# Expert stage of a decoder layer: layers ordered by unit, transposes between the units, turned rows twice buffered, one tile fewer, stores ahead of the token copy

## The chip, the cores and the metric

The kernel runs on one core of a Trainium2 chip. Its engines are TensorE (PE in the profile, PEld for its weight loads), VectorE (DVE), ScalarE (ACT), GpSimd (POOL) and SyncE (SP, which here only issues DMAs). Each engine works through its own instructions in order and waits for others by semaphores. The metric is the device time of one execution in microseconds (us); the median of several runs is given.

## The reference, cut to what matters

The reference is one decoder layer over 4096 tokens (64 sequences of 64) of width 128, in float32. It has three parts, each followed by a layer norm: a banded linear attention, a cross-attention of 16 heads that keeps the six largest scores of a row, and a mixture of eight experts. The change touches the code of the third part alone:

```python
x = input_features.reshape(-1, D)                      # 4096 x 128
eid = jnp.argmax(x @ centroids.T, axis=-1)             # one expert for each token
alpha = jax.nn.sigmoid(jnp.sum(x * centroids[eid], axis=-1, keepdims=True))
xn = (x - mu) * jax.lax.rsqrt(var + EPS)               # mu, var of each token
xln = xn * ln_g[eid] + ln_b[eid]
for e in range(E):                                     # E = 8, F = 512
    h = jax.nn.relu(xln @ w1[e] + b1[e])
    ffn = ffn + onehot[:, e:e + 1] * (h @ w2[e] + b2[e])
out = x + alpha * ffn
...
x = _layernorm(x + out, axis=-1)
```

## The kernel before, in words

The first two parts run as a pipeline over 16 pairs of 128-token tiles. While they run, each token is routed: its row (128 values, then gate, token number, mean and inverse deviation) is scattered to a region of its expert in DRAM, named `slots`. When all tokens are there, a table of tiles is made: for each of 40 tiles of 128 rows (`TILES`), the expert and the place of its first row. The regions are padded with rows whose token number is out of bounds; a store leaves these out. Eight experts can fill at most 39 tiles that hold a token, since 4096 tokens fill 32 tiles and each expert leaves at most one unfinished.

The expert stage works on the 40 tiles two by two; the two tiles of a pair are the units u = 0 and u = 1, and there are 20 pairs (`EPAIRS`). Each engine has a function `expert_turn(i, on, odd, expert)`, which holds that engine's share of turn i. Four stages overlap: in turn i, pair a = i is in `scale`, pair b = i - 1 in `hidden`, pair c = i - 2 in `result`, and pair d = i - 3 in `store`. The helper `pipeline` writes turns 0 to 5 out, runs turns 6 to 19 as a loop of seven rounds of two turns each, and writes turns 20 to 22 out for what is left. A round of the loop (and each turn that is written out) begins on VectorE, ScalarE and TensorE with a load of the pair's expert numbers from a table into registers (L293), from which register instructions cut single numbers. Nothing plans the order: on each engine it is the order of the source, and the waits are written out by hand (`wait_ge`, and `after` and `after_alone` for counts that may be zero or depend on the loop).

What a pair goes through:

- SyncE loads 128 rows of `slots` into `g_in` (L388), two pairs ahead, once g_norm and GpSimd's adds of the pair that lay there are done.
- `scale`: VectorE normalises the rows (`g_norm`, L942); TensorE transposes them into PSUM (L1250); VectorE multiplies and adds the expert's scale and shift on the way to SBUF (`g_ln_t`, L985). ScalarE copies the expert's first weight matrix (`w1_own`, L664). GpSimd doubles the rows (`g_two`, L523) and keeps gate and token number (`g_cols`, L524).
- `hidden`: TensorE makes four products for each unit (L1243), ScalarE adds the bias and takes the relu in four instructions (`h_t`, L686).
- `result`: TensorE accumulates four products for each unit (L1233); VectorE adds the second bias (`y_sb`, L952), applies the gate and adds the doubled row (`zz`, L967), and takes statistics (`bn_stats` L971, `bn_aggr` L979). GpSimd copies the token numbers as integers (`g_tok`, L508). That copy waits for the landing of the stores that last read this one of the two `g_tok` buffers.
- `store`: ScalarE makes the inverse deviation of the statistics by a logarithm and an exponential (L673, L675), VectorE normalises (`g_out`, L959), and GpSimd issues one indirect DMA for each unit that scatters the rows to `out` by token number (L514).

The orders that the change touches are these. On TensorE a turn is: result of both units, hidden layer of both units, both transposes. On ScalarE: inverse deviations, h_t of both units, w1_own of both units. On VectorE: g_norm, y_sb, g_out, zz, bn_stats, bn_aggr and g_ln_t, each for both units. On GpSimd: token copy of pair c, stores of pair d, then the adds of pair a. `g_ln_t` has one buffer for each unit, so VectorE writes it only when the hidden layer of the pair before has read it (L983).

Of the kernel before, what the change touches and what calls it, by code (L numbers as in the profile page):

```python
# [30 lines left out]
P = 128  # L31
BATCH, SEQ, D = 64, 64, 128
# [30 lines left out]
def build(nc, x, ctx, w_qkv, b_qkv, ln_w, ln_b, wq, bq, wk, bk, wv, bv, wo, bo,  # L63
          centroids, ffn_g, ffn_b, w1, b1, w2, b2, out, slots):
    es = ExitStack()
    with es:
# [120 lines left out]
        g_ln_t = sb("g_ln_t", [P, 2, P])  # L187
# [210 lines left out]
        def _(pool):  # L398
# [100 lines left out]
            def expert_turn(i, on, odd, expert):  # L499
                scale, hidden, result, store = on  # L500
                a, c, d = i, i - 2, i - 3
                if result:

                    after_alone(pool, (stored[odd][0], 16 * (c >> 1)),
                                      (stored[odd][1], 16 * (c >> 1)),
                                      (res_done[0], c + 1),
                                      (res_done[1], c + 1))
                    pool.tensor_copy(g_tok[:, odd, :], g_cols[:, odd, :, TOK - D]).then_inc(tok_done, 1)  # L508
                if store:
                    for u in range(2):  # L510

                        after_alone(pool, (tok_done, d + 1),
                                          (gout_done[u], d + 1))
                        pool.indirect_dma_start(out=out, out_offset=bass.IndirectOffsetOnAxis(ap=g_tok[:, 1 - odd, u:u + 1], axis=0),  # L514
                                                in_=g_out[:, 1 - odd, u, :], in_offset=None, bounds_check=TOKENS - 1,
                                                oob_is_err=False).then_inc(stored[1 - odd][u], 16)
# [16 lines left out]
        def _(act):  # L533
# [133 lines left out]
            def expert_turn(i, on, odd, expert):  # L667
                scale, hidden, result, store = on
                a, b, d = i, i - 1, i - 3
                if store:  # L670
                    for u in range(2):
# [9 lines left out]
                for u in range(2):  # L681
                    if hidden:
# [5 lines left out]
                if scale:  # L688
                    for u in range(2):
# [6 lines left out]
        def _(dve):  # L696
# [238 lines left out]
            def expert_turn(i, on, odd, expert):  # L935
# [8 lines left out]
                if result:  # L944
# [4 lines left out]
                    for u in range(2):  # L949
                        after(dve, zz_done[u], c)  # L950
                        dve.wait_ge(y_ps[u], c + 1)
                        dve.tensor_tensor(y_sb[:, u, :], (bank_v, bank_c)[u][:, 0:D],  # L952
                                          b2_sb[:, bass.ds(own[u], 1), :].rearrange("p e f -> p (e f)"),
                                          ALU.add).then_inc(y_done[u], 1)
                if store:
                    for u in range(2):
# [3 lines left out]
                                          ALU.subtract, ALU.mult).then_inc(gout_done[u], 1)  # L960
                if result:
                    for u in range(2):

                        after(dve, gout_done[u], c)
                        dve.wait_ge(res_done[u], c + 1)
                        dve.wait_ge(y_done[u], c + 1)
                        dve.scalar_tensor_tensor(out=zz[:, u, :], in0=y_sb[:, u, :], scalar=g_cols[:, odd, u, GATE - D:GATE - D + 1],  # L967
                                                 in1=g_two[:, odd, u, :], op0=ALU.mult, op1=ALU.add).then_inc(zz_done[u], 1)
                    for u in range(2):
                        after_alone(dve, (zz_done[u], c + 1))  # L970
                        dve.bn_stats(g_stats[:, u, :], zz[:, u, :]).then_inc(gbn_done[u], 1)  # L971
                if scale:
                    normed = [expert(odd, 0, u) for u in range(2)]
                    for e in normed:
                        dve.compute_val(e)  # L975
                if result:
                    for u in range(2):
                        after_alone(dve, (gbn_done[u], c + 1))
                        dve.bn_aggr(g_mv[:, u, :], g_stats[:, u, :]).then_inc(gmv_done[u], 1)  # L979
                if scale:  # L980
                    for u in range(2):

                        after(dve, h_ps[u], a)  # L983
                        dve.wait_ge(gt_ps[u], a + 1)
                        dve.tensor_scalar(g_ln_t[:, u, :], bank_s[:, 2 + u, 0:P], g_t[:, bass.ds(normed[u], 1)],  # L985
                                          b_t[:, bass.ds(normed[u], 1)], ALU.mult, ALU.add).then_inc(gt_done[u], 1)

# [4 lines left out]
        def _(pe):  # L992
# [227 lines left out]
            def expert_turn(i, on, odd, expert):  # L1220
# [7 lines left out]
                for u in range(2):  # L1228
                    if result:
# [7 lines left out]
                for u in range(2):  # L1237
                    if hidden:
# [7 lines left out]
                if scale:  # L1246
                    for u in range(2):
                        after(pe, gt_done[u], a)
                        pe.wait_ge(norm_done[u], a + 1)
                        nc.tensor.transpose(bank_s[:, 2 + u, 0:P], g_norm[:, u, :], ident[:]).then_inc(gt_ps[u], 1)  # L1250
# [29 lines left out]
```

## Time and profile before

The three runs shown have a median of 399.2 us (398.81 to 403.03). The profiled execution took 400.47 us, and its span from the first to the last instruction is 398.7 us, so 1.8 us lie around it. The mean granted clock of TensorE was 0.927 of full speed.

| stretch, us | PE busy | DVE busy | ACT busy | POOL busy | PE clock |
|---|---|---|---|---|---|
| 0 to 285, attention, cross-attention, routing | 240.07 | 234.74 | 179.81 | 90.12 | 0.94 |
| 285 to 300, first turns of the expert stage | 10.29 | 6.65 | 6.08 | 3.57 | 0.63 |
| 300 to 377.5, expert stage | 71.95 | 67.06 | 65.56 | 53.09 | 1.00 |
| 377.5 to 398.7, its end | 4.49 | 6.21 | 4.86 | 9.02 | 0.67 |

Busy time is the time in which an instruction ran on the engine; instructions of a sequencer (waits, register work, branches) are not counted. Neighbours on one engine may overlap, and the timeline merges neighbours of one line: "0.59 ... x2" is the time from the start of the first to the end of the second. The chain of waits that ended last runs through VectorE from 320 us on, with "issue" (time in which an engine waited for nothing that the profile shows) as the largest share of it.

### The profile page before, as it was taken

Reading aid. Unit: us, or ns where it says so; the run is one execution under the profiler, and the core shown is the slowest. Engines: PE = TensorE matmul, PEld = TensorE weight load, DVE = VectorE, ACT = ScalarE, POOL = GpSimd, SP = SyncE. Lnnn points to the kernel's source line nnn. Section 1 sums busy time; section 2 is a strip of 40 time slices with the busy share of each in tenths; the row PEclk is TensorE's granted clock in tenths of the full one; section 3 lists DMA queues with packets and bytes.
Section 4 is the critical chain, followed back from the end, with each engine's and each line's share of the span. In section 5 each row is a group of like instructions: output and inputs, shape, how many; then the busy total and the mean of one; then the engine's idle time right before and its main releaser. Section 6 shows DMA issues by size and latency. Waiting matters only on the chain. (4 is left out here: it accounts for less than half of the span.)

```text
span 398.7 us, 13210 instructions
## 1 busy us (share of the span) xinstructions
PE 326.8 (82%) x3364; PEld 243.3 (61%) x3396; DVE 314.7 (79%) x1550; ACT 256.3 (64%) x747; POOL 155.8 (39%) x364
## 2 busy tenths in 40 slices
PE   4568999999999999999999987774099999899930
PEld 3435576676675665665675654452089888888820
DVE  0458799999999999999999988634558888888850
ACT  1435777677687677678678766431139888888830
POOL 5611221441441441451351342121234777667661
PEclk9988999999999999999999999865569999999985
DMA  3121111111233233133133101000211212121100
GB/s 102 52 55 40 29 47 43 46 52 40 53 105 94 57 102 99 50 102 104 47 102 82 42 23 28 8 15 14 81 44 44 60 53 59 48 58 55 40 20 0
DMA packets 36272, 21.90 MB, mean 55 GB/s; under 512 B 5177, under 2 KB 34169, under 8 KB 36234
## 3 DMA queue, kind: packets, MB, share of 16 engines
q1 hardware_dynamic: 33316, 16.91, 16.4%
q0 software_dynamic: 2304, 4.27, 3.2%
q8 instruction: 16, 0.26, 0.3%
q10 hardware_dynamic: 614, 0.28, 0.2%
q14 instruction: 22, 0.18, 0.2%
HBM read 12.37 MB, written 5.39 MB: 45 GB/s over the span
## 5 line engine op out<-in xcount | busy, mean ns | idle before, releaser
L728 DVE MAX8 top<-bank_s 128x8 f32<-128x64 f32 x512 | 69.8, 211 | 7.9 <-PE bank_s L1010 7.9
L553 ACT ACTIVATE p_t<-bank_s 128x1024 f32<-128x1024 f32 x32 | 32.8, 1024 | 37.7 <-PE bank_s L1046 37.7
L686 ACT ACTIVATE h_t<-bank_s,par_t 128x128 f32<-128x128 f32 x160 | 43.6, 381 | 18.6 <-PE bank_s L1243 18.6
L481 POOL DMA_INDIRECT slots<-rows,slot x32 | 31.7, 990 | 56.2 <-DVE slot L870 51.3
L514 POOL DMA_INDIRECT out<-g_out,g_tok x40 | 39.9, 998 | 21.3 <-POOL g_tok L508 10.3
L459 POOL CAST parts<-top 128x16 bf16<-128x16 f32 x32 | 6.5, 202 | 105.3 <-DVE top L728 105.3
L1243 PE MATMUL bank_s<-g_ln_t,w_own 128*128 128x128 f32 x320 | 41.5, 285 | 0.6 <-DVE g_ln_t L985 0.5
L1243 PEld LDWEIGHTS bank_s<-g_ln_t,w_own 128*128 128x128 f32 x320 | 38.9, 199 | 2.5 <-issue 1.6
L734 DVE TENSOR_TENSOR out_of<-bank_s,top 128x1024 bf16<-128x1024 f32 x32 | 39.0, 1217 | 0.4
L1010 PE MATMUL bank_s<-k_diag,qx_t 64*64 64x512 f32 x256 | 36.4, 640 | 3.1 <-DMA k_diag<-kx_t 3.1
L1046 PEld LDWEIGHTS bank_s<-ident,prob 128*128 128x128 f32 x256 | 28.3, 144 | 16.0 <-ACT prob L559 15.6
L559 ACT ACTIVATE prob<-bank_s 128x1024 f32<-128x1024 f32 x32 | 32.6, 1019 | 5.9 <-PE bank_s L1037 5.5
L1046 PE MATMUL bank_s<-ident,prob 128*128 128x128 f32 x256 | 35.5, 283 | 0.3
L1233 PE MATMUL bank_v<-w_sb,h_t 128*128 x160 | 23.7, 293 | 5.4 <-ACT h_t L686 5.4
L664 ACT ACTIVATE w_own<-w_sb 128x512 f32 x40 | 23.8, 673 | 6.4 <-DVE round_code L930 6.4
L942 DVE TENSOR_SCALAR g_norm<-g_in 128x128 f32<-128x128 f32 x40 | 17.4, 511 | 11.2 <-issue 6.8
L1233 PEld LDWEIGHTS bank_v<-w_sb,h_t 128*128 128x128 f32 x160 | 20.5, 197 | 8.6 <-issue 8.5
L1175 PE MATMUL bank_s<-x_t,wqkv_sb 128*128 128x256 f32 x64 | 19.0, 421 | 5.2 <-ACT x_t L624 2.7
L1095 PE MATMUL bank_s<-p_t,v_diag 128*32 128x64 f32 x1024 | 18.4, 226 | 5.3 <-ACT p_t L553 5.2
L1095 PEld LDWEIGHTS bank_s<-p_t,v_diag 128*32 128x32 f32 x1024 | 16.2, 114 | 8.8 <-issue 8.8
L1233 PE MATMUL bank_c<-w_sb,h_t 128*128 x160 | 21.6, 278 | 0.0
L523 POOL TENSOR_TENSOR g_two<-g_in 128x128 f32<-128x128 f32 x40 | 16.3, 407 | 12.6 <-DMA g_in<-slots 6.8
(189 smaller groups left out, 789.4 us busy)
## 6 DMA issues: line engine op xcount, KB each, us to landing
k_diag<-kx_t SPq DMA_DIRECT2D x128, 32.0 KB, 2.0
w_sb<-in_L_ffn_w SPq DMA_DIRECT2D x16, 256.0 KB, 2.7
g_in<-slots SPq DMA_DIRECT2D x40, 66.0 KB, 1.8
x_in<-in_x SPq DMA_DIRECT2D x16, 128.0 KB, 2.8
c_in<-in_ctx SPq DMA_DIRECT2D x16, 128.0 KB, 2.1
out<-g_out,g_tok POOLq DMA_INDIRECT x40, 2.2
slots<-rows,slot POOLq DMA_INDIRECT x32, 2.3
b_sb<-in_L_ffn_b SPq DMA_DIRECT2D x8, 64.0 KB, 3.5
```

The source lines that it names most:

```text
L481: pool.indirect_dma_start(out=slots[:], out_offset=bass.IndirectOffsetOnAxis(ap=slot[:, u:u + 1], axis=0), in_=rows[:, u, :], in_offset=No ...
L514: pool.indirect_dma_start(out=out, out_offset=bass.IndirectOffsetOnAxis(ap=g_tok[:, 1 - odd, u:u + 1], axis=0), in_=g_out[:, 1 - odd, u, : ...
L553: act.activation(p_t[:, u].rearrange("p j q -> p (j q)"), bank_s[:, 2 * u:2 * u + 2, :].rearrange("p b n -> p (b n)"), ACT.Copy).then_inc( ...
L559: act.activation(prob[:, u].rearrange("p h k -> p (h k)"), bank_s[:, 2 * u:2 * u + 2, :].rearrange("p b n -> p (b n)"), ACT.Exp, scale=flo ...
L686: act.activation(h_t[:, u, P * k:P * k + P], bank_s[:, u, P * k:P * k + P], ACT.Relu, bias=b1_t[:, bass.ds(own[u] * FC + k, 1)]).then_inc( ...
L728: last = dve.max(top8[:, u, h, :], bank_s[:, 2 * u + h // (HEADS // 2), SEQ * (h % (HEADS // 2)):SEQ * (h % (HEADS // 2)) + SEQ])
L734: dve.tensor_tensor(out_of[:, u], of_unit(u), top8[:, u, :, TOP - 1:TOP].to_broadcast([P, HEADS, SEQ]), ALU.is_lt).then_inc(out_done[u], 1)
L1010: last = nc.tensor.matmul(bank_s[SEQ * q:SEQ * q + SEQ, 2 * u + c, :], qx_t[half, 1 - odd, P * u + SEQ * q:P * u + SEQ * q + SEQ], k_diag[ ...
L1046: last = nc.tensor.transpose(bank_s[:, 2 * u + j // 4, P * (j % 4):P * (j % 4) + P], flat[:, P * j:P * j + P], ident[:])
L1095: last = nc.tensor.matmul(bank_s[32 * t:32 * t + 32, 2, at:at + SEQ], v_diag[:, odd, 2 * u + q, 4 * b + t, :], p_t[:, u, 4 * b + t, SEQ * ...
L1233: last = nc.tensor.matmul((bank_v, bank_c)[u][:, 0:D], h_t[:, u, P * k:P * k + P], w2_sb[:, bass.ds(own[u], 1), D * k:D * k + D].rearrange ...
L1243: last = nc.tensor.matmul(bank_s[:, u, P * k:P * k + P], w1_own[:, u, P * k:P * k + P], g_ln_t[:, u, :], start=True, stop=True)
```

## The change

Five edits, all in the expert stage:

- TensorE takes the layers unit by unit: result of unit 0, hidden layer of unit 0, the transposes of both units, result of unit 1, hidden layer of unit 1. ScalarE follows: h_t and w1_own of unit 0, then both of unit 1.
- VectorE's order becomes: g_norm of both units; the register work of both sets of expert numbers; g_out of both units; y_sb and zz of unit 0; g_ln_t of both units; y_sb and zz of unit 1; bn_stats and bn_aggr of both units.
- `g_ln_t` gets a second buffer, by the parity of the turn, and its wait is for the hidden layer one pair earlier.
- The last pair is treated as one unit in the stages after `scale` (`units`), so that tile 40 is neither computed nor stored.
- GpSimd issues the stores of pair d ahead of the token copy of pair c. The last waits count one store fewer.

The diff, cut where lines are only moved or indented:

```diff
-        g_ln_t = sb("g_ln_t", [P, 2, P])
+        g_ln_t = sb("g_ln_t", [P, 2, 2, P])
...
+        def units(n):
+            return range(1) if nth(n, EPAIRS - 1) else range(2)
... GpSimd
+                if store:
+                    for u in units(d):
+                        after_alone(pool, (tok_done, d + 1),
+                                          (gout_done[u], d + 1))
+                        pool.indirect_dma_start(out=out, ...).then_inc(stored[1 - odd][u], 16)
                 if result:
                     after_alone(pool, (stored[odd][0], 16 * (c >> 1)),
                                       (stored[odd][1], 16 * (c >> 1)), ...)
                     pool.tensor_copy(g_tok[:, odd, :], g_cols[:, odd, :, TOK - D]).then_inc(tok_done, 1)
-                if store:
-                    for u in range(2):
... (the same stores)
-                    pool.wait_ge(stored[q][u], 16 * (EPAIRS // 2))
+                    pool.wait_ge(stored[q][u], 16 * (EPAIRS // 2 - q * u))
... ScalarE
                 if store:
-                    for u in range(2):
+                    for u in units(d):
...
                 for u in range(2):
-                    if hidden:
+                    if hidden and u in units(b):
... (h_t of unit u)
-                if scale:
-                    for u in range(2):
+                    if scale:
                         own_weights(a, u, expert(odd, 0, u))
... VectorE, behind g_norm and the numbers of pair c
+                if scale:
+                    normed = [expert(odd, 0, u) for u in range(2)]
+                    for e in normed:
+                        dve.compute_val(e)
                 if store:
-                    for u in range(2):
+                    for u in units(d):
... (g_out)
+                def ended(u):
+                    after(dve, zz_done[u], c)
+                    dve.wait_ge(y_ps[u], c + 1)
+                    dve.tensor_tensor(y_sb[:, u, :], ...).then_inc(y_done[u], 1)
+                    after(dve, gout_done[u], c)
+                    dve.wait_ge(res_done[u], c + 1)
+                    dve.wait_ge(y_done[u], c + 1)
+                    dve.scalar_tensor_tensor(out=zz[:, u, :], in0=y_sb[:, u, :], ...).then_inc(zz_done[u], 1)
+                if result:
+                    ended(0)
+                if scale:
+                    for u in range(2):
+                        after(dve, h_ps[u], a - 1)
+                        dve.wait_ge(gt_ps[u], a + 1)
+                        dve.tensor_scalar(g_ln_t[:, odd, u, :], bank_s[:, 2 + u, 0:P], ...).then_inc(gt_done[u], 1)
+                if result:
+                    if 1 in units(c):
+                        ended(1)
+                    for u in units(c):
... (bn_stats, then bn_aggr)
... TensorE
                 for u in range(2):
-                    if result:
+                    if result and u in units(c):
... (result of unit u)
-                for u in range(2):
-                    if hidden:
+                    if hidden and u in units(b):
...
                             last = nc.tensor.matmul(bank_s[:, u, P * k:P * k + P], w1_own[:, u, P * k:P * k + P],
-                                                    g_ln_t[:, u, :], start=True, stop=True)
+                                                    g_ln_t[:, 1 - odd, u, :], start=True, stop=True)
-                if scale:
-                    for u in range(2):
+                    if scale and u == 0:
+                        for v in range(2):
... (transpose of unit v)
```

## Rows read from the trace of the kernel before

**Rows 1.** Timeline of GpSimd, one turn: start, length, instruction, [idle before, releaser].
```profile
346.21 1.05 POOL L514 DMA_INDIRECT out<-g_out,g_tok  x1 [0.30 <-issue]
347.28 0.41 POOL L523 TENSOR_TENSOR g_two<-g_in 128x128 f32<-128x128 f32 x1
...
348.74 0.18 POOL L508 CAST g_tok<-g_cols 128x2 uint32<-128x2 f32 x1 [0.42 <-POOL g_cols L524]
349.59 1.01 POOL L514 DMA_INDIRECT out<-g_out,g_tok  x1 [0.67 <-POOL g_tok L508]
350.90 0.97 POOL L514 DMA_INDIRECT out<-g_out,g_tok  x1 [0.30 <-issue]
```

**Rows 2.** Landing lines of the DMAs on tiles g_out and g_in, in that order.
```profile
DMA to landing us min/median/max: 2.1/2.2/2.9
...
DMA to landing us min/median/max: 1.7/1.8/2.7
```

**Rows 3.** Timeline of VectorE, one round of the loop (346 to 356).
```profile
346.08 0.59 DVE L942 TENSOR_SCALAR g_norm<-g_in 128x128 f32<-128x128 f32 x2
...
347.05 1.23 DVE L959 TENSOR_SCALAR g_out<-zz,g_mv,g_rstd 128x128 f32<-128x128 f32 x2
348.20 0.60 DVE L967 SCALAR_TENSOR_TENSOR zz<-y_sb,g_cols,g_two 128x128 f32<-128x128 f32 x2
...
349.22 0.28 DVE L979 BATCH_NORM_AGGREGATE g_mv<-g_stats 128x2 f32<-128x6 f32 x2
349.61 0.73 DVE L985 TENSOR_SCALAR g_ln_t<-bank_s,par_t 128x128 f32<-128x128 f32 x2
351.16 1.23 DVE L942 TENSOR_SCALAR g_norm<-g_in 128x128 f32<-128x128 f32 x2 [0.82 <-issue]
...
355.37 0.59 DVE L942 TENSOR_SCALAR g_norm<-g_in 128x128 f32<-128x128 f32 x2
```

**Rows 4.** Timeline of VectorE, g_norm of turns 6 and 18.
```profile
314.24 1.02 DVE L942 TENSOR_SCALAR g_norm<-g_in 128x128 f32<-128x128 f32 x2 [0.64 <-issue]
...
369.56 0.75 DVE L942 TENSOR_SCALAR g_norm<-g_in 128x128 f32<-128x128 f32 x1 [0.82 <-issue]
```

**Rows 5.** Chain of waits, 349 to 353: start, length, engine's sequencer (DVEq) and line.
```profile
351.31 0.04 DVEq L948
...
351.53 0.04 DVEq L948
```

**Rows 6.** Timeline of TensorE, then of ScalarE, in the same round.
```profile
350.60 1.95 PE L1243 MATMUL bank_s<-g_ln_t,w_own 128*128 128x128 f32 x16
...
351.89 2.17 ACT L686 ACTIVATE h_t<-bank_s,par_t 128x128 f32<-128x128 f32 x8 [0.72 <-PE bank_s L1243]
353.90 1.20 ACT L664 ACTIVATE w_own<-w_sb 128x512 f32 x2
354.94 0.25 ACT L673 ACTIVATE g_lnv<-g_mv 128x1 f32<-128x1 f32 x1
```

**Rows 7.** Timeline of VectorE, turns 20 to 22.
```profile
379.30 1.26 DVE L959 TENSOR_SCALAR g_out<-zz,g_mv,g_rstd 128x128 f32<-128x128 f32 x2
...
382.72 0.29 DVE L952 TENSOR_TENSOR y_sb<-bank_v,b_sb 128x128 f32<-128x128 f32 x1 [0.96 <-issue]
...
383.14 0.60 DVE L959 TENSOR_SCALAR g_out<-zz,g_mv,g_rstd 128x128 f32<-128x128 f32 x2
383.65 0.61 DVE L967 SCALAR_TENSOR_TENSOR zz<-y_sb,g_cols,g_two 128x128 f32<-128x128 f32 x2
...
384.57 0.37 DVE L979 BATCH_NORM_AGGREGATE g_mv<-g_stats 128x2 f32<-128x6 f32 x2
385.48 0.60 DVE L959 TENSOR_SCALAR g_out<-zz,g_mv,g_rstd 128x128 f32<-128x128 f32 x2 [0.54 <-ACT g_rstd L675]
```

**Rows 8.** Timeline of GpSimd, the end of the stage.
```profile
385.47 0.18 POOL L508 CAST g_tok<-g_cols 128x2 uint32<-128x2 f32 x1 [1.32 <-issue]
...
390.16 0.97 POOL L514 DMA_INDIRECT out<-g_out,g_tok  x1 [0.30 <-issue]
```

More of the change, by code:

```diff
@@ L501, in expert_turn @@
                 a, c, d = i, i - 2, i - 3
+                if store:
+                    for u in units(d):
+                        after_alone(pool, (tok_done, d + 1),
+                                          (gout_done[u], d + 1))
+                        pool.indirect_dma_start(out=out, out_offset=bass.IndirectOffsetOnAxis(ap=g_tok[:, 1 - odd, u:u + 1], axis=0),
+                                                in_=g_out[:, 1 - odd, u, :], in_offset=None, bounds_check=TOKENS - 1,
+                                                oob_is_err=False).then_inc(stored[1 - odd][u], 16)
                 if result:
@@ L960, in expert_turn @@
                                           ALU.subtract, ALU.mult).then_inc(gout_done[u], 1)
+                def ended(u):
+                    after(dve, zz_done[u], c)
+                    dve.wait_ge(y_ps[u], c + 1)
+                    dve.tensor_tensor(y_sb[:, u, :], (bank_v, bank_c)[u][:, 0:D],
+                                      b2_sb[:, bass.ds(own[u], 1), :].rearrange("p e f -> p (e f)"),
+                                      ALU.add).then_inc(y_done[u], 1)
+                    after(dve, gout_done[u], c)
+                    dve.wait_ge(res_done[u], c + 1)
+                    dve.wait_ge(y_done[u], c + 1)
+                    dve.scalar_tensor_tensor(out=zz[:, u, :], in0=y_sb[:, u, :], scalar=g_cols[:, odd, u, GATE - D:GATE - D + 1],
+                                             in1=g_two[:, odd, u, :], op0=ALU.mult, op1=ALU.add).then_inc(zz_done[u], 1)
@@ L961, in expert_turn @@
                 if result:
+                    ended(0)
+                if scale:
                     for u in range(2):
[L964 to L968, printed above, removed]
@@ L969, in expert_turn @@
-                    for u in range(2):
+                        after(dve, h_ps[u], a - 1)
+                        dve.wait_ge(gt_ps[u], a + 1)
+                        dve.tensor_scalar(g_ln_t[:, odd, u, :], bank_s[:, 2 + u, 0:P], g_t[:, bass.ds(normed[u], 1)],
+                                          b_t[:, bass.ds(normed[u], 1)], ALU.mult, ALU.add).then_inc(gt_done[u], 1)
+                if result:
+                    if 1 in units(c):
+                        ended(1)
+                    for u in units(c):
@@ L970, in expert_turn @@
                         after_alone(dve, (zz_done[u], c + 1))
                         dve.bn_stats(g_stats[:, u, :], zz[:, u, :]).then_inc(gbn_done[u], 1)
-                if scale:
-                    normed = [expert(odd, 0, u) for u in range(2)]
-                    for e in normed:
-                        dve.compute_val(e)
-                if result:
-                    for u in range(2):
+                    for u in units(c):
                         after_alone(dve, (gbn_done[u], c + 1))
@@ L1243, in expert_turn @@
                             last = nc.tensor.matmul(bank_s[:, u, P * k:P * k + P], w1_own[:, u, P * k:P * k + P],
-                                                    g_ln_t[:, u, :], start=True, stop=True)
+                                                    g_ln_t[:, 1 - odd, u, :], start=True, stop=True)
                         last.then_inc(h_ps[u], 1)
[L1246 to L1250, printed above, removed]
+                    if scale and u == 0:
+                        for v in range(2):
+                            after(pe, gt_done[v], a)
+                            pe.wait_ge(norm_done[v], a + 1)
+                            nc.tensor.transpose(bank_s[:, 2 + v, 0:P], g_norm[:, v, :], ident[:]).then_inc(gt_ps[v], 1)
             pipeline(pe, expert_turn, EXPERT_STAGES, EPAIRS, EXPERT_STAGES + 2, lambda r: round_experts(pe, r))
```

18 lines of the change are left out of this document (removed).

## The prediction

> **What bounds the kernel now.** The page first: four engines are busy for most of its last slices, so busy shares don't name a bound. The change acts between the first g_norm and the last store, issued at 390.16 [rows 8]; there I read the timelines of single engines, where a pattern of two turns (one round of the loop) repeats.
>
> GpSimd's timeline shows a loop that feeds itself [rows 1]. A turn's second store begins at 346.21; the adds follow from 347.28; then the engine does nothing until the token copy at 348.74, and the next stores begin at 349.59 and 350.90. The profile puts that idle time down to the add before it, but the copy writes the token list that the store of 346.21 still reads, and it waits for that store's landing, 2.1 to 2.9 us after its start [rows 2]: 346.21 and 2.3 make 348.5. So a turn is landing 2.5, copy to store 0.85, store to store 1.31: 4.7. Nothing in it waits for another engine.
>
> VectorE's timeline [rows 3] has the same length: g_norm starts at 346.08, 351.16, 355.37, 9.29 for a round, and 9.22 is the mean of the six rounds between the g_norm of 314.24 and that of 369.56 [rows 4]. Its work alone is shorter. The pair of g_norm takes 0.59 at 346.08 and 1.23 at 351.16; the pair of g_out takes 1.23 at 347.05, beside GpSimd's adds [rows 1]. Those excesses, some 0.64 each and two in the round of [rows 3], are time in which GpSimd keeps it out, so it goes at GpSimd's pace. TensorE and ScalarE wait inside the round: ScalarE stood idle 0.72 ahead of its h_t [rows 6].
>
> **What the change removes on GpSimd.** With stores ahead of the copy, the copy waits for the stores of the turn before, a whole turn old. The 4.7 loop opens. What is left per turn is two stores (1.31 and 0.97), a copy and the adds (347.28 to 0.42 ahead of 348.74), with gaps about 4.1 [rows 1], and it now waits first for g_out. SyncE's loads hang on the adds; these end about 5.0 after g_out begins, a load lands 1.8 later [rows 2], and g_norm two turns on needs it at about 8.8: covered by 2.0.
>
> **What VectorE's new order costs.** I lay out one turn from the start of its bn_aggr (t=0), now the last thing in a turn. Second bn_aggr 0.18 later (two take 0.37 [rows 7]). g_norm after a register step and a wait, 0.22: 0.40. Then both sets of expert numbers, eight register steps ahead of g_out: four of them go from 351.31 to 351.53, 0.074 apart, first 0.14 behind the start of g_norm [rows 3, 5]; eight are 0.59, and the count and wait of g_out about 0.2: g_out at 1.33. Before, y_sb and the add's tail hid such steps; now the engine has only two g_norm to do there. Second g_out 0.25 later, y_sb(0) at 1.83. zz(0) now needs the y_sb just ahead of it: 0.29 [rows 7] and 0.13 for the semaphore: 2.25, where two unrelated instructions start 0.26 apart (two zz in 0.60, one in 0.34 [rows 3]). g_ln_t at 2.54 and 2.87 (0.29 behind, as bn_aggr to g_ln_t at 349.32 and 349.61; 0.33 apart), y_sb(1) 3.19, zz(1) 3.61, and 0.66 to bn_aggr (383.91, the second of the pair of 383.65, to 384.57 [rows 7]): 4.27. A turn that goes round the loop adds the table load: from the second g_ln_t (349.61 and 0.33) to g_norm is 1.22, against 0.31 ahead of the g_norm of 355.37, whose g_ln_t follow their bn_aggr in the same way [rows 3]; so 0.91, and 1.05 as nothing of 0.4 runs on meanwhile: 5.32. A round is 9.6, without any wait for others.
>
> Bounds: the dependent start may cost as little as 0.26 (four in a round, 0.16 each: 9.0), and half of the eight steps may be hidden as well (0.3 a turn: 8.4, where ScalarE's 8.7, below, would decide); upward, GpSimd's lock on g_norm and g_out as now, up to two excesses of 0.64: 10.9, of which I hold 10.3 for the far end, as the steps between g_norm and g_out leave 0.3 a turn in which a held-up g_norm costs nothing. I take 9.6, nearest to [rows 5, 7], which are the same instructions in the same relation.
>
> **The round trip to ScalarE.** g_out follows its bn_aggr by about 1.1 in an odd turn; before, g_ln_t, g_norm and y_sb lay between. With ScalarE free the trip takes 0.91 (bn_aggr of the last turn at 384.57 to g_out at 385.48, [rows 7]: 0.54 of it idle), so it is just hidden. But ScalarE gets there only behind its last copy of weights, and that hangs on g_norm by way of TensorE: from the end of g_norm 0.45 to the first product of unit 1's second layer, 0.9 for it, 1.06 for its first layer with the end (16 halves take 1.95 [rows 6], so 8 take 0.9, plus the fill), 0.23 to h_t, 1.0 for four of them (eight take 2.17), 0.52 for a copy of weights (two take 1.20), 0.5 and 0.1 for two activations and the start (one takes 0.25 [rows 6]): 4.75. VectorE by itself is there 4.6 after the g_norm of the loop's turn, so g_out is late by 0.15 once a round. The round is 9.75.
>
> **TensorE.** Four groups of 0.9 (16 halves in 1.95 are two of them [rows 6]) and two transposes make 3.9 a turn; alternation moves unit 0's products ahead of the transposes and gives ScalarE its input early. That wins nothing while VectorE sets the round: y_sb(0) needs a product ended about 1 us before. Cover gone, it would cost what ScalarE's present idle time is, 0.7. The second buffer of g_ln_t removes the wait for the hidden layer; needed, since g_ln_t now comes ahead of unit 1's hidden layer, and at no time by itself.
>
> **The end.** From g_out of turn 20 (379.30) to the last store's start (390.16) is 10.86 [rows 7, 8]. GpSimd's copy at 385.47 stood 1.32 idle for a landing, and four stores then go one behind the other, about 1.3 each [rows 1]. Now: g_out of turn 21 comes 3.55 after that of turn 20 (3.84 before, less the excess, more the dependent starts); its two stores start 4.8 and 6.1 after, the copy ends 7.1, and the one remaining store starts 0.85 later: 7.95. The dropped tile saves its store, 1.3 of these 2.9; its instructions on the other engines lie beside other work. The wait and drain behind the last store stay.
>
> **The sum.** Turns written out at the start: three with results pay a table load each (0.96 idle at 382.72 [rows 7] less what register steps hid), 4.8 against 4.6, and 0.2 on entry to the loop: +0.8. Seven rounds at 9.75 instead of 9.22: +3.7. End: -2.9. Together +1.6. The profiled execution took 400.47 with a span of 398.7, 1.27 over the median of 399.2; its like should then show a span of about 400.3, and the median 400.8. A measurement here tells 1%, 4 us, from no change.
>
> **Rivals.**
> - *VectorE's waits for itself are free.* The Trainium skill, "VectorE: DVE Perf Modes", section "The DRAIN you can't avoid", says that the next operation starts only when the pipe is empty and a semaphore in between costs nothing extra; by it the dependent starts would be no later than any others. Here a zz starts 0.26 after the one ahead, which takes 0.34 [rows 3], so neighbours overlap, and the trace speaks against it. As a mechanism of this kernel: no 0.16 in four places, round 9.0 to 9.1; -1.2 in the loop, +0.2 at the start, -2.9: 395.3. For it: the register steps may hide more than I count. Chance 0.2, half of it under 395.2.
> - *VectorE isn't the bound at all*: the round falls to ScalarE's 4.3 a turn (h_t 2.0, weights 1.04, four activations at some 0.2, half a microsecond of waits for TensorE [rows 6]), 8.7: -3.6, -2.9 and nothing at the start: 392.7. Chance 0.08.
> - *Slower: the lock.* g_out now starts the stores, so GpSimd's copy and adds come 3.5 to 5.0 after g_out, where the next g_norm (3.3 to 4.4) and g_out lie. If each round keeps 0.55 of the present 1.3 of excess on top of 9.75, it is 10.3: +7.6, +0.8, -2.9: 404.7. It decides once a round is over 10.1. The skill's "SBUF — State Buffer", section "Who interferes with whom", says that the shared ports are held for the whole instruction and the other engine blocks; g_out at 347.05 agrees, but the second g_norm of 346.08 ran its 0.34 inside the store of 346.21 to 347.26, so a store doesn't hold them throughout. By the rule for whole stores the excess would be the present one and the sum this rival's. Chance 0.2.
> - *The copy still waits*, for something else that I take to be done, and GpSimd keeps 4.6 a turn: 399.5. Chance 0.05.
>
> **The numbers.** My case has 0.47: 400.8, from 397.5 to 403.8. Faster by over 1% (below 395.2): 0.1 and 0.08, 0.18. Slower (above 403.2): 0.18 of the lock and 0.05 of my case, 0.23. Within: 0.59. The range 394.5 to 405 leaves out part of the two outer rivals, about 0.1 on each side.
>
> **What will show it.** GpSimd's idle time ahead of the token copy gone and an idle time ahead of the store, put down to g_out, in its place: right about the loop. VectorE's g_norm 9.6 to 9.9 apart per round, g_out 0.9 behind g_norm, zz 0.42 behind y_sb: right about the order. Rounds under 9.2 make me wrong in the register steps or dependent starts; g_norm and g_out over 0.6 in most rounds, the lock. Last store 7 to 9 us behind the g_out of turn 20: right about the end.

## The result, and the profile of the changed kernel

The changed kernel takes 403.73 us (median of 17 runs, 402.21 to 406.13); the kernel before took 400.95 in the runs beside it (17 runs, 398.75 to 403.03). The ratio is 1.0073, 95% interval 1.0053 to 1.0092: 0.7% or 2.9 us more. The profiled execution took 403.59 us with a span of 401.8, 3.1 more than the span of before.

VectorE's timeline of the changed kernel (start, length, instruction, [idle before, releaser]) answers to [rows 3, 4, 7]: g_norm of turn 6, then one round with the loop's turn at 344.97 and the odd turn at 349.28, g_norm of turn 18, and the end.

```profile
314.98 0.61 DVE L945 TENSOR_SCALAR g_norm<-g_in 128x128 f32<-128x128 f32 x2 [0.91 <-issue]
...
344.97 0.74 DVE L945 TENSOR_SCALAR g_norm<-g_in 128x128 f32<-128x128 f32 x2 [1.10 <-issue]
345.94 0.60 DVE L960 TENSOR_SCALAR g_out<-zz,g_mv,g_rstd 128x128 f32<-128x128 f32 x2 [0.23 <-issue]
346.46 0.28 DVE L967 TENSOR_TENSOR y_sb<-bank_v,b_sb 128x128 f32<-128x128 f32 x1
346.88 0.35 DVE L973 SCALAR_TENSOR_TENSOR zz<-y_sb,g_cols,g_two 128x128 f32<-128x128 f32 x1
...
348.23 0.35 DVE L973 SCALAR_TENSOR_TENSOR zz<-y_sb,g_cols,g_two 128x128 f32<-128x128 f32 x1
348.50 0.48 DVE L990 BATCH_NORM_STATS2 g_stats<-zz 128x6 f32<-128x128 f32 x2
348.89 0.37 DVE L993 BATCH_NORM_AGGREGATE g_mv<-g_stats 128x2 f32<-128x6 f32 x2
349.28 0.60 DVE L945 TENSOR_SCALAR g_norm<-g_in 128x128 f32<-128x128 f32 x2
350.44 0.68 DVE L960 TENSOR_SCALAR g_out<-zz,g_mv,g_rstd 128x128 f32<-128x128 f32 x2 [0.56 <-ACT g_rstd L679]
...
353.49 0.37 DVE L993 BATCH_NORM_AGGREGATE g_mv<-g_stats 128x2 f32<-128x6 f32 x2
354.95 0.73 DVE L945 TENSOR_SCALAR g_norm<-g_in 128x128 f32<-128x128 f32 x2 [1.09 <-issue]
...
374.92 0.75 DVE L945 TENSOR_SCALAR g_norm<-g_in 128x128 f32<-128x128 f32 x2 [1.10 <-issue]
...
384.83 0.81 DVE L960 TENSOR_SCALAR g_out<-zz,g_mv,g_rstd 128x128 f32<-128x128 f32 x2 [1.02 <-ACT g_rstd L679]
...
387.04 0.35 DVE L973 SCALAR_TENSOR_TENSOR zz<-y_sb,g_cols,g_two 128x128 f32<-128x128 f32 x1 [0.51 <-DVE y_sb L967]
...
388.78 0.60 DVE L960 TENSOR_SCALAR g_out<-zz,g_mv,g_rstd 128x128 f32<-128x128 f32 x2 [0.71 <-ACT g_rstd L679]
```

The loss can be read off these rows. The loop begins 0.74 later (314.98 against 314.24 [rows 4]). Six rounds take 59.94 instead of 55.32, so 9.99 each instead of 9.22: +4.62. From g_norm of turn 18 to g_out of turn 20 it is 9.91 instead of 9.74: +0.17. The last store begins 8.47 behind that g_out, 10.86 before [rows 7, 8]: -2.39. The sum is 3.14, the whole of the 3.1.

GpSimd's timeline, an add beside the loop's g_norm, one turn in the loop, then the end; it answers to [rows 1, 8].

```profile
344.98 0.39 POOL L527 TENSOR_TENSOR g_two<-g_in 128x128 f32<-128x128 f32 x1
...
347.18 1.01 POOL L511 DMA_INDIRECT out<-g_out,g_tok  x1 [1.69 <-DVE g_out L960]
348.50 0.97 POOL L511 DMA_INDIRECT out<-g_out,g_tok  x1 [0.31 <-issue]
349.46 0.20 POOL L520 CAST g_tok<-g_cols 128x2 uint32<-128x2 f32 x1
...
351.75 1.01 POOL L511 DMA_INDIRECT out<-g_out,g_tok  x1 [0.84 <-DVE g_out L960]
...
390.01 0.98 POOL L511 DMA_INDIRECT out<-g_out,g_tok  x1 [1.26 <-DVE g_out L960]
...
392.25 0.21 POOL L520 CAST g_tok<-g_cols 128x2 uint32<-128x2 f32 x1
393.30 0.97 POOL L511 DMA_INDIRECT out<-g_out,g_tok  x1 [0.84 <-issue]
```

The token copy now follows the stores at once, and GpSimd's idle time stands ahead of the store, put down to g_out. GpSimd waits; VectorE sets the pace, and in the odd turn VectorE waits for ScalarE (0.56 ahead of 350.44). TensorE's, then ScalarE's timeline ahead of that g_out, answering to [rows 6]:

```profile
345.51 0.65 PE L1256 MATMUL bank_s<-ident,g_norm 128*128 128x128 f32 x2 [0.79 <-DVE g_norm L945]
...
347.07 1.06 PE L1249 MATMUL bank_s<-g_ln_t,w_own 128*128 128x128 f32 x8
...
348.35 1.14 ACT L690 ACTIVATE h_t<-bank_s,par_t 128x128 f32<-128x128 f32 x4 [1.38 <-PE bank_s L1249]
349.37 0.65 ACT L668 ACTIVATE w_own<-w_sb 128x512 f32 x1
349.88 0.22 ACT L677 ACTIVATE g_lnv<-g_mv 128x1 f32<-128x1 f32 x1
350.13 0.20 ACT L679 ACTIVATE g_rstd<-g_lnv 128x1 f32<-128x1 f32 x1
```

ScalarE stands idle 1.38 for unit 1's hidden layer, which on TensorE (347.07) is queued behind the transposes (345.51), and these wait for g_norm; then it goes through h_t, a copy of weights and the two activations without a gap.

### The profile page after: what moved, and what is told of

It is laid out like the page before. It is cut to its first block and busy times, and to the rows that moved or that the text cites. A ratio compares the mean times of both kernels' runs of the same rounds, so it can differ in the third digit from the quotient of the medians.

```text
span 401.8 us, 13170 instructions
## 1 busy us (share of the span) xinstructions
PE 330.1 (82%) x3379; PEld 243.2 (61%) x3380; DVE 310.8 (77%) x1545; ACT 257.9 (64%) x741; POOL 153.2 (38%) x363
## 3 DMA queue, kind: packets, MB, share of 16 engines
q0 software_dynamic: 2272, 4.27, 3.2%
## 5 line engine op out<-in xcount | busy, mean ns | idle before, releaser
L690 ACT ACTIVATE h_t<-bank_s,par_t 128x128 f32<-128x128 f32 x156 | 44.6, 368 | 22.0 <-PE bank_s L1249 17.2
L511 POOL DMA_INDIRECT out<-g_out,g_tok x39 | 38.6, 989 | 31.4 <-DVE g_out L960 24.7
L1249 PE MATMUL bank_s<-g_ln_t,w_own 128*128 128x128 f32 x312 | 42.9, 282 | 0.5 <-DVE g_ln_t L983 0.5
L1017 PE MATMUL bank_s<-k_diag,qx_t 64*64 64x512 f32 x256 | 34.8, 614 | 2.4 <-DMA k_diag<-kx_t 2.1
L668 ACT ACTIVATE w_own<-w_sb 128x512 f32 x40 | 25.7, 644 | 6.4 <-DVE round_code L933 6.4
L1240 PE MATMUL bank_v<-w_sb,h_t 128*128 x160 | 22.2, 281 | 2.9 <-issue 2.1
L945 DVE TENSOR_SCALAR g_norm<-g_in 128x128 f32<-128x128 f32 x40 | 13.8, 382 | 13.9 <-issue 9.8
L1182 PE MATMUL bank_s<-x_t,wqkv_sb 128*128 128x256 f32 x64 | 19.9, 438 | 5.2 <-ACT x_t L628 2.6
L1240 PEld LDWEIGHTS bank_v<-w_sb,h_t 128*128 128x128 f32 x160 | 19.5, 191 | 4.6 <-issue 4.6
L1256 PE MATMUL bank_s<-ident,g_norm 128*128 128x128 f32 x40 | 12.2, 316 | 11.7 <-DVE g_norm L945 11.5
```

The source lines that it names most:

```text
L668: act.activation(w1_own[:, u, :], w1_sb[:, bass.ds(expert, 1), :].rearrange("p e f -> p (e f)"), ACT.Copy).then_inc(w1_done[u], 1)
L690: act.activation(h_t[:, u, P * k:P * k + P], bank_s[:, u, P * k:P * k + P], ACT.Relu, bias=b1_t[:, bass.ds(own[u] * FC + k, 1)]).then_inc( ...
L1017: last = nc.tensor.matmul(bank_s[SEQ * q:SEQ * q + SEQ, 2 * u + c, :], qx_t[half, 1 - odd, P * u + SEQ * q:P * u + SEQ * q + SEQ], k_diag[ ...
L1240: last = nc.tensor.matmul((bank_v, bank_c)[u][:, 0:D], h_t[:, u, P * k:P * k + P], w2_sb[:, bass.ds(own[u], 1), D * k:D * k + D].rearrange ...
```

## The experiments

Nine kernels were run, in three groups, each beside runs of the kernel before (medians 399.86, 400.47 and 400.61 there). The table gives the median, the ratio to before with its interval, and four lengths read off each profiled execution: the whole stage (first g_norm to the end of the span), its written-out start (first g_norm to that of turn 6), the mean of six rounds (g_norm of turn 6 to turn 18), and the lag of the last store behind g_out of turn 20. A ratio compares runs side by side and can differ by 0.1% from the quotient of two medians. The four lengths are of one execution each. The stage is given since the code ahead of it is the same in all of them, and yet its first g_norm lies anywhere between 287.09 and 290.70: single executions scatter by 3.6 us ahead of the stage.

| kernel | median | ratio (95%) | stage | start | round | end |
|---|---|---|---|---|---|---|
| before | 400.95 | 1 | 109.98 | 25.51 | 9.22 | 10.86 |
| changed | 403.73 | 1.0073 (1.0053-1.0092) | 113.22 | 26.37 | 9.99 | 8.47 |
| e1 stores first | 396.04 | 0.9915 (0.9878-0.9952) | 106.08 | 24.96 | 8.96 | 9.63 |
| e2 and tile 40 dropped | 394.77 | 0.9872 (0.9832-0.9912) | 104.36 | 24.95 | 8.85 | 8.17 |
| e3 changed, copy first | 402.78 | 1.0068 (1.0035-1.0102) | 111.75 | 25.54 | 9.86 | 8.25 |
| e4 changed, y_sb ahead | 400.42 | 1.0007 (0.9978-1.0035) | 110.70 | 25.02 | 9.87 | 7.88 |
| e5 changed, layers by kind | 402.74 | 1.0048 (1.0028-1.0067) | 112.60 | 27.59 | 9.73 | 8.45 |
| e6 changed, old VectorE order | 418.20 | 1.0436 (1.0406-1.0467) | 127.80 | 29.33 | 11.56 | 7.86 |
| e7 e5, numbers in a wait | 400.29 | 1.0003 (0.9975-1.0031) | 109.99 | 27.22 | 9.44 | 8.26 |
| e8 changed, deviations earlier | 400.01 | 0.9992 (0.9971-1.0014) | 109.83 | 25.72 | 9.60 | 8.48 |
| e9 changed, both moves | 398.90 | 0.9960 (0.9936-0.9984) | 108.67 | 25.46 | 9.47 | 8.46 |

**e1: the kernel before, GpSimd's stores ahead of the token copy, and nothing else.**

```diff
 (GpSimd, a turn of the kernel before)
+    stores of pair d
     token copy of pair c
-    stores of pair d
```

> The kernel before, with GpSimd's stores ahead of the token copy and nothing else. My theory (GpSimd's landing loop paces the kernel before at 9.2 us a round): the loop opens, the round falls to what VectorE and ScalarE need, 8.6 to 8.8, and the landing wait at the end goes: 400.95 - 7 x 0.5 - 1.3, ratio to before 0.988. Rival (VectorE paces the kernel before by itself): the round stays at 9.2 and only the end gains 1.3, ratio 0.997. In the trace: idle time ahead of the token copy gone, ahead of the store put down to g_out.

Measured: 0.9915, 3.4 us faster, a little less than expected; a round of 8.96, the last store 1.23 nearer to the g_out of turn 20. GpSimd's timeline of e1 between two first stores:

```profile
372.36 1.01 POOL L507 DMA_INDIRECT out<-g_out,g_tok  x1 [0.16 <-issue]
373.68 0.97 POOL L507 DMA_INDIRECT out<-g_out,g_tok  x1 [0.30 <-issue]
374.64 0.20 POOL L516 CAST g_tok<-g_cols 128x2 uint32<-128x2 f32 x1
...
376.52 1.01 POOL L507 DMA_INDIRECT out<-g_out,g_tok  x1 [0.16 <-issue]
```

GpSimd was the pace of before: where it waits for nobody it now needs 4.16 a turn instead of 4.6. What follows next is VectorE's old order, 8.96 a round (of its idle time between 316 and 374 the profile puts only 1.6 us down to others, loads of g_in); only 0.26 to 0.37 of a round (with e2) had been hidden under GpSimd.

**e2: e1, and the last pair treated as one unit.**

```diff
 (kernel before, besides the order of e1)
+def units(n): return range(1) if nth(n, EPAIRS - 1) else range(2)
-for u in range(2):
+for u in units(d):     # and units(c), units(b) in the other stages
```

> As the run with the stores first alone, and tile forty dropped as in the change; the order of the layers, the transposes and VectorE's turn are those of before. Theory: one store of 1.3 us less at the very end and nothing else, so 1.3 below the run with the stores first alone, ratio to before 0.985; if the two parts of the change on GpSimd are what is good in it, this is faster than both kernels. Rival: the dropped instructions hang on the path elsewhere, 2.5 us or more; or the last store was covered, 0.

Measured: 0.9872, and the end 1.46 shorter than in e1, about what was expected, though the intervals of the two ratios overlap. This is the fastest of all, 5 us ahead of before and, by the ratios, 8 ahead of the changed kernel. What the change does on VectorE, TensorE and ScalarE is worth 0.9872 to 1.0073, a loss of 2.0%.

**e3: the changed kernel with the token copy first again.**

```diff
 (GpSimd, a turn of the changed kernel)
+    token copy of pair c
     stores of pair d
-    token copy of pair c
```

> The changed kernel with the token copy back ahead of the stores. Theory (GpSimd's loop of 4.65 a turn is under the changed round's 4.99, so opening it gave the loop nothing): round still 9.98, only the end is longer, by the landing wait and the copy, 1.3 to 2 us over the changed kernel's 403.7: 405.4, ratio to before 1.011. Rival (the loop still counts, as the stores now hang on g_out and the copy on their landing): rounds of 10.3 or more, 408.

Measured: 1.0068, no loss. The expected loss at the end didn't come either (8.25 against 8.47). VectorE's timeline of e3 in an odd turn, GpSimd's beside it, then GpSimd's at the end:

```profile
350.14 1.20 DVE L945 TENSOR_SCALAR g_norm<-g_in 128x128 f32<-128x128 f32 x2
...
350.33 0.42 POOL L527 TENSOR_TENSOR g_two<-g_in 128x128 f32<-128x128 f32 x1
...
388.23 0.97 POOL L518 DMA_INDIRECT out<-g_out,g_tok  x1 [0.30 <-issue]
390.52 0.31 POOL L512 CAST g_tok<-g_cols 128x2 uint32<-128x2 f32 x1 [1.32 <-DMA out<-g_out,g_tok]
391.37 0.98 POOL L518 DMA_INDIRECT out<-g_out,g_tok  x1 [0.54 <-POOL g_tok L512]
```

The copy waits for a landing again, 1.32, but in a time in which the changed kernel waits for g_out of turn 21 (1.26 ahead of 390.01). Under the slower rounds the edit that wins most alone wins nothing. The rounds are slow for another reason, though: in the odd turn g_norm now meets GpSimd's adds and takes 1.20 instead of 0.60, and g_out follows it at 351.25 without waiting for g_rstd.

**e4: the changed kernel with y_sb of unit 0 ahead of g_out on VectorE.**

```diff
 (VectorE, a turn of the changed kernel)
+    y_sb of unit 0
     g_out of both units
-    y_sb of unit 0
     zz of unit 0
```

> The changed kernel with y_sb of unit 0 moved ahead of both g_out on VectorE, so that two g_out lie between y_sb(0) and zz(0), and y_sb between g_norm and g_out. Theory (VectorE's own chain sets the changed round: dependent start of zz 0.16 a turn, the trip to ScalarE 0.3 in the odd turn): zz(0) comes 1.76 behind g_norm in both turns instead of 1.93 and 2.18, round 9.4 instead of 9.98, 7 x 0.58 = 4 us less than the changed kernel, 399.7, ratio to before 0.997. Rival (TensorE and ScalarE set it by the chain from g_norm over the transposes): the round stays within 0.1 of 9.98 and the time within 1 us of 403.7.

Measured: 1.0007, 2.6 us better than the changed kernel, less than expected, and the profiled execution shows little of it in the rounds (9.87): the start is 1.35 shorter (but e3, which differs from the changed kernel on GpSimd alone, has 0.83 of that), the end 0.59, six rounds 0.7. From the loop's g_norm to the odd one it fell from 4.31 to 4.16, but the odd g_out, at 350.58, still waited for g_rstd (0.36): the chain through TensorE and ScalarE had become the floor. VectorE's timeline of e4, the loop's g_norm:

```profile
344.90 0.94 DVE L945 TENSOR_SCALAR g_norm<-g_in 128x128 f32<-128x128 f32 x2 [1.10 <-issue]
```

It takes 0.94 beside GpSimd instead of 0.74 in the changed kernel, and g_out stands 4.74 behind its end in both: the chain hangs on the end of that pair, so the move gave 0.2 back there.

**e5: the changed kernel with TensorE and ScalarE in the order of before.**

```diff
 (TensorE, a turn; ScalarE likewise)
-    result 0, hidden 0, transposes, result 1, hidden 1
+    result 0, result 1, hidden 0, hidden 1, transposes
```

> The changed kernel with TensorE and ScalarE in the order of before (both results, both hidden layers, both transposes; all h_t, then both weight copies); VectorE's new order, second buffer, 39 tiles and stores first stay. Theory: in the changed kernel the transposes stand ahead of unit 1's hidden layer on TensorE, so that h_t, the last weight copy and the inverse deviations on ScalarE hang on the g_norm of the same turn, and g_out is late by 0.2 to 0.3 once a round. With the old order they hang on the g_norm of the turn before: the wait of g_out for g_rstd goes, the round falls from 9.98 to 9.6 to 9.7, the time by about 2.3 us (ratio to before about 1.002). Rival, the alternation is worth something to a VectorE that sets the round: y_sb(0) or g_ln_t waits instead, the round is 9.98 or more, ratio 1.007 or more.

Measured: 1.0048, a round of 9.73. The wait of g_out for g_rstd is gone in the rounds, but not all of it is won: the odd turn takes 4.33 from bn_aggr to bn_aggr, and VectorE's timeline of e5 shows why:

```profile
351.31 0.35 DVE L974 SCALAR_TENSOR_TENSOR zz<-y_sb,g_cols,g_two 128x128 f32<-128x128 f32 x1
351.74 0.73 DVE L984 TENSOR_SCALAR g_ln_t<-bank_s,par_t 128x128 f32<-128x128 f32 x2
```

g_ln_t comes 0.43 behind zz instead of 0.29, since the transposes now end last on TensorE (351.25 to 351.64). And the written-out start is 1.2 longer. So in these profiles alternation shortens the start by 1.2 and costs 0.26 in each round; together it loses 0.6 us by the stages and 1.0 by the ratios, whose intervals overlap.

**e6: the changed kernel with VectorE's order of before.**

```diff
 (VectorE, a turn of the changed kernel)
+    y_sb of both units, g_out, zz, bn_stats, bn_aggr of both, g_ln_t
-    g_out, y_sb and zz of unit 0, g_ln_t, y_sb and zz of unit 1, bn_stats, bn_aggr
```

> The changed kernel with VectorE's order of before (both y_sb ahead of g_out, statistics ahead of g_ln_t, numbers of the normalised pair behind bn_stats); the alternation on TensorE and ScalarE, the second buffer, 39 tiles and stores first stay. Theory: the result of unit 1 now stands behind the transposes on TensorE, which wait for g_norm, so y_sb of unit 1 is ready about 2.1 us after g_norm starts where the order asks for it at 0.95: 0.8 to 1.15 late in each turn, a round of 10.5 to 11.1, ratio 1.016 to 1.028. The new order of VectorE is then what the alternation asks for, and dearer orders of VectorE are its price. Rival, VectorE's new order alone costs what the change costs and the alternation costs nothing: round 8.9 to 9.1, ratio 0.988 to 0.992.

Measured: 1.0436, a round of 11.56, more than expected. VectorE's timeline of e6:

```profile
347.50 0.28 DVE L956 TENSOR_TENSOR y_sb<-bank_v,b_sb 128x128 f32<-128x128 f32 x1
349.33 0.29 DVE L956 TENSOR_TENSOR y_sb<-bank_c,b_sb 128x128 f32<-128x128 f32 x1 [1.54 <-PE bank_c L1237]
```

y_sb of unit 1 waits 1.5 in each turn for a product queued behind the transposes. The alternation needs VectorE's new order. The reverse does not hold: e5 has that order without the alternation and is no slower than the changed kernel.

**e7: e5, with four register steps moved into a wait.**

```diff
 (VectorE of e5)
-    numbers of the normalised pair ahead of g_out
     y_sb of unit 0
+    numbers of the normalised pair
     zz of unit 0 (waits for y_sb)
```

> The kernel with TensorE and ScalarE in the order of before (e5), and on VectorE the four register steps for the experts of the normalised pair moved from ahead of g_out to between y_sb and zz of unit 0, where VectorE waits 0.42 for its own y_sb. Theory: eight register steps of 0.074 ahead of g_out are paid in full in every turn, four of them are free in that wait, so g_out comes 0.7 behind g_norm instead of 0.97 and the round falls by 0.6 against the same kernel without the move, to about 9.05; ratio to before about 0.991. Rival, the steps are hidden behind g_norm already (the order is paid for by the dependent starts alone): no change, round 9.6, ratio 1.002.

Measured: 1.0003; a round 0.29 shorter than e5, half of what was expected. VectorE's, then GpSimd's timeline of e7:

```profile
346.84 0.60 DVE L946 TENSOR_SCALAR g_norm<-g_in 128x128 f32<-128x128 f32 x2
347.48 0.96 DVE L957 TENSOR_SCALAR g_out<-zz,g_mv,g_rstd 128x128 f32<-128x128 f32 x2
...
347.47 0.39 POOL L527 TENSOR_TENSOR g_two<-g_in 128x128 f32<-128x128 f32 x1 [0.24 <-POOL g_tok L520]
```

g_out comes 0.68 behind g_norm in the loop's turn, where it was 0.97, and 0.64 in the odd one shown here, where it was 0.85. So the four steps did cost 0.29 and 0.21; in the odd turn g_out now starts right behind g_norm and can come no earlier. There it also starts together with GpSimd's add and takes 0.96 instead of 0.60: the lock (VectorE and GpSimd keeping each other out) takes the 0.21 back and more.

**e8: the changed kernel with the inverse deviations ahead of ScalarE's last copy of weights.**

```diff
 (ScalarE, a turn of the changed kernel)
-    inverse deviations of pair d
     h_t 0, w1_own 0, h_t 1
+    inverse deviations of pair c   (the next turn's pair d)
     w1_own 1
```

> The changed kernel with one move on ScalarE: the inverse deviations of a pair's statistics stand ahead of the last weight copy of the same turn, instead of behind it at the head of the next. Theory: in the odd turn they come 0.52 earlier, g_out no longer waits for g_rstd (3.8 us of waits in 7 rounds, up to 0.6 each), the round falls from 9.98 to 9.7, the time by 1.6 to 2.0 us with nothing else changed (ratio to before about 1.003). Rival, the excess of the round over 9.6 comes from collisions of VectorE with GpSimd alone: no change, round 9.98, ratio 1.007.

Measured: 0.9992, 3.3 us better than the changed kernel and more than expected, a round of 9.60. VectorE's timeline of e8, then GpSimd's beside g_out:

```profile
346.88 0.37 DVE L993 BATCH_NORM_AGGREGATE g_mv<-g_stats 128x2 f32<-128x6 f32 x2
347.26 0.60 DVE L945 TENSOR_SCALAR g_norm<-g_in 128x128 f32<-128x128 f32 x2
348.11 0.60 DVE L960 TENSOR_SCALAR g_out<-zz,g_mv,g_rstd 128x128 f32<-128x128 f32 x2 [0.25 <-ACT g_rstd L691]
...
351.08 0.37 DVE L993 BATCH_NORM_AGGREGATE g_mv<-g_stats 128x2 f32<-128x6 f32 x2
...
347.89 0.39 POOL L527 TENSOR_TENSOR g_two<-g_in 128x128 f32<-128x128 f32 x1 [0.24 <-POOL g_tok L520]
348.23 0.27 POOL L528 COPY g_cols<-g_in 128x4 f32<-128x4 f32 x1
```

The odd turn falls from 4.59 to 4.20 between the two bn_aggr, and the round to what VectorE's own instructions were reckoned at. The 0.25 that the profile puts down to g_rstd at 348.11 is no wait for ScalarE: g_rstd of unit 0 was done at 347.81, and e5 has the same 0.25 as "issue". The activations of a pair, moved past one copy, undo the loss against the kernel before, though not that against e2.

**e9: the changed kernel with both moves, e7's and e8's.**

```diff
 (the changed kernel)
+    the move of e8 on ScalarE
+    the move of e7 on VectorE
```

> The changed kernel, alternation included, with both small moves: inverse deviations ahead of the last weight copy on ScalarE (e8, round 9.60) and the four register steps for the normalised pair inside the wait of zz for y_sb on VectorE (e7, which won 0.29 of a round in one of its two turns and lost the other 0.29 to g_out running beside GpSimd's adds). Theory, the steps cost what they last and the lock takes part of it back: round 9.05 to 9.35, ratio to before 0.987 to 0.993, so level with or a little behind the kernel that only puts the stores first and drops the tile. Rival, g_out waits for g_rstd again as soon as it comes earlier: round 9.5 to 9.6, ratio 0.997 to 0.999.

Measured: 0.9960, between the two. VectorE's timeline of e9:

```profile
348.57 0.60 DVE L945 TENSOR_SCALAR g_norm<-g_in 128x128 f32<-128x128 f32 x2
349.50 0.68 DVE L956 TENSOR_SCALAR g_out<-zz,g_mv,g_rstd 128x128 f32<-128x128 f32 x2 [0.33 <-ACT g_rstd L691]
```

The loop's turn gave its 0.3; in the odd one g_out, due 0.64 behind g_norm, waits for g_rstd again and comes 0.93 behind. With this order on TensorE the way from g_norm by the transposes, the hidden layer and h_t to g_rstd decides when the odd g_out comes, 4.21 behind the end of the loop's g_norm here (344.56 and 0.73), and VectorE wins nothing more by being there earlier.

## Why the prediction was right, and where it wasn't

It gave 400.8 against a median of 399.2, +0.4%, and within 1% as the likeliest outcome; the change cost 0.7%. The measured 403.73 lies at the far end of its own case (403.8) and above the 403.2 from which it speaks of slower. Of the 2.9 between 400.8 and 403.73, 1.75 come from the kernel before, which took 400.95 in the runs beside it; the rest is the change, 2.8 by the medians where the sum has 1.6. Step by step:

- *What bounds before*: right. With nothing but the two blocks on GpSimd exchanged the round falls (e1), and the idle time ahead of the copy goes. That the copy might still wait is refuted.
- *VectorE's new order, 9.6 a round*: right in the sum, 9.60 where ScalarE is not waited for (e8), 4.20 and 5.40 for its turns against 4.27 and 5.32, so that two small errors cancel. Of its parts, the four steps of numbers are worth 0.21 to 0.29 in a turn (e7), and zz starts 0.42 behind its y_sb (346.46 to 346.88), while the instruction after the second zz, which reads another buffer, starts 0.27 behind it (348.23 to 348.50). So the rival of free waits falls, though e4 shows that y_sb ahead of g_out would have saved some of them. The Trainium skill, "VectorE: DVE Perf Modes", section "The DRAIN you can't avoid", has the next operation start only when the pipe is empty, one that is not held starting earlier, and found no extra cost of a semaphore in its own test. The first agrees with the instruction here that starts inside its neighbour's 0.35; on the second the measurement differs, as the one that waits starts 0.14 behind the end of a 0.28 one.
- *The round trip to ScalarE, 0.15 a round*: the step that failed most. Its chain was right (4.75 reckoned; 4.73 from the end of the second g_norm, 345.71, to g_out at 350.44). VectorE's own arrival was put too late, at 4.6 behind that end: in the odd turn g_out stands 0.85 behind g_norm (e5, e8), so it would have been there at 350.13, 4.42 behind, and 0.31 ahead of ScalarE, not 0.15. Most of that is a meeting with GpSimd that the sum left out: the loop's g_norm begins with an add (344.97 and 344.98) and takes 0.74 instead of 0.60, which starts ScalarE's chain 0.14 later. The prediction lets a held-up g_norm cost nothing. For VectorE that is so (g_out comes 0.97 behind g_norm in e3 too, where the pair takes 0.63), but ScalarE's chain hangs on the pair's end (e4). And being late, g_out fell beside GpSimd's second add and took 0.68 instead of 0.60. Together 0.39 a round (9.99 against 9.60, and just above the 9.6 to 9.9 of its signs), 0.24 more than reckoned, 0.22 of it by these two meetings; that share is worked out from the rows, as no run takes the first meeting away alone. Six rounds came to +4.62 where the prediction has 3.2, and the seventh, which runs into the end, to 0.17 instead of 0.53.
- *TensorE, alternation wins nothing*: right for the stage as a whole, but it isn't neutral: it makes the wait for ScalarE, 0.26 a round net (e5), and gives 1.2 back at the start, which the prediction hadn't.
- *The end, 7.95*: 8.47. The dropped tile was reckoned at 1.3 and is worth 1.46 (e1 to e2). The missing 0.5 is g_out of turn 21, 3.95 behind that of turn 20 instead of 3.55, and the token copy, which ends 1.2 behind the start of the second store and not 1.0 (0.97 and 0.21 make that). Two holdups in those 3.95 were not in the sum: g_out of turn 20 met GpSimd's add of 384.91 and took 0.81 instead of 0.60, and a zz starts 0.51 behind its y_sb, where the rounds have 0.13; what fills these 0.38 the rows do not show. The 0.71 ahead of 388.78 the profile puts down to g_rstd, but that was done at 388.35; VectorE's load of expert numbers (L293) runs there, which the prediction had. Beside the tile the end gained 0.9, not 1.6, and in the changed kernel that does not come from the order of the stores: e3 has it too.
- *The start, +0.8*: +0.86 in the changed kernel's profile (26.37 against 25.51; the 0.74 above has the first g_norm 0.12 earlier), but e3 and e8, with the same order on VectorE, have +0.03 and +0.21. So the hit is in part chance.
- *The lock*: smaller than the rival had it, but not gone. The groups of the two instructions in the rounds (314 to 384; count, busy time, mean ns of one, idle time ahead), before, then changed:

```profile
L959 DVE TENSOR_SCALAR g_out<-zz,g_mv,g_rstd 128x128 f32<-128x128 f32 x32 | 13.9, 473 | 0.0
L942 DVE TENSOR_SCALAR g_norm<-g_in 128x128 f32<-128x128 f32 x28 | 12.3, 521 | 6.2 <-issue 5.6 <-DMA g_in<-slots 0.6
```

```profile
L945 DVE TENSOR_SCALAR g_norm<-g_in 128x128 f32<-128x128 f32 x28 | 9.2, 370 | 7.7 <-issue 7.6
L960 DVE TENSOR_SCALAR g_out<-zz,g_mv,g_rstd 128x128 f32<-128x128 f32 x28 | 9.1, 367 | 5.6 <-ACT g_rstd L679 3.8 <-issue 1.8
```

  One g_norm fell from 521 to 370 ns and one g_out from 473 to 367, close to the 350 of one by itself. What is left sits in the same two places of each round, the loop's g_norm (0.74) and the odd g_out (0.68), and these are the two meetings counted above; by the prediction's own sign, over 0.6 in most rounds, the lock is there. Other orders bring more of it back: 1.20 for the odd g_norm in e3, 0.94 for the loop's in e4, 0.96 for g_out in e7.

What the prediction hadn't asked is what the edits are worth apart. e1 and e2 give it: the GpSimd edit alone opens 9.22 down to VectorE's old order at 8.9, and the rest of the change raises that by 1.1. Whether e2 could be bettered by the second buffer of g_ln_t alone wasn't tried.

## What to carry to other kernels

When an edit opens the loop that sets the pace, find what the next engine would do alone, and time that edit by itself before others go with it: here two blocks exchanged and a tile dropped were worth 1.3%, and a reordering of three engines in the same change lost 2.0%. A step moved ahead on an in-order engine takes its wait along: the transposes ahead of unit 1's layers put ScalarE, and by it VectorE, behind the same turn's g_norm. Lateness is the difference of two chains, so both need the same care; here the long one was right to 0.02 us and the short one wrong by 0.18, mostly since the instruction from which both are counted was held up 0.14 by another engine.

## What the runs showed of the hardware

- The stretch ahead of the stage, the same code in all eleven profiles, took 287.09 to 290.70 us. A profile's span alone can thus hide or feign 3 us; the length of the stage, from its first instruction, orders the kernels as their ratios do, but for e3 and e5, which change places.
- A meeting of VectorE and GpSimd has no fixed price and either can pay it. g_out begun together with an add took 0.96 (e7); begun 0.22 behind one it took its undisturbed 0.60, and GpSimd's copy after it 0.27 instead of 0.18 (e8); a g_norm begun 0.19 ahead of an add took 0.71, and that add 0.42 (e3, whose pair takes 1.20). The Trainium skill, "SBUF — State Buffer", section "Who interferes with whom", says that the order of issue decides which of the two is blocked, and that the ports are held for the whole instruction. e7 and e8 agree with the first, e3 does not, as its g_norm began first and paid; and the g_out of e8 ran beside the last 0.17 of that add's 0.39 and lost nothing. GpSimd's spans are rough in these profiles, which may account for part of the difference.
